# The first microseconds of a fused attention and int8 layer: LN1 steps on VectorE, identity matmuls on TensorE

### What is the reference?

```python
x = x + attn(layernorm(x))       # 16 heads of 16, rope on q and k, softmax, biases on q, k, v, o
x = x + ffn(layernorm(x), rhs)   # rows and columns rounded to int8 by absmax, one 256x256 product
```

### What was edited?

VectorE now adds epsilon to batch 0's variances, and forms the shift from mean and reciprocal root in one instruction; GpSimd does only the power for batch 0. VectorE permutes q's weights between these two steps, and k's after normalising; each permutation waits for its own weights, and TensorE's projections wait for their own permutation. TensorE multiplies the bf16 identity by itself 84 times, into a bank that is not read before it is overwritten, ahead of the first transposes. Later batches do the same work as before, with a counter shifted by one batch. The order in which the loads are issued is the same in both kernels: x on SyncE's queue; wq, wk, tables and biases on ScalarE's.

```diff
@@ -69,6 +69,7 @@
 FIRST, END = LOAD_X + 16, 16 * B
 CONSTS = 5
 ROPE_LOADS, BIAS_LOADS = 16 * 6, 16 * 5
+WARM_UPS = 84
 PER_STACKS = 16 * 4 * len(GROUPS)
 
 def place(b, offset):
@@ -221,11 +222,14 @@
         table_scratch = probs[:, 3, 0, 0:TT]
         ones16 = probs[:, 2, 1, 0:P].bitcast(BF16)
 
-        weights_loaded = sem("weights_loaded")
+        weights_loaded = [sem(f"weights_loaded{n}") for n in range(2)]
         rhs_loaded = sem("rhs_loaded")
         rope_loaded = sem("rope_loaded")
         bias_loaded = sem("bias_loaded")
         first_x = [sem(f"first_x{n}") for n in range(TT)]
+        first_var = sem("first_var")
+        first_rstd = sem("first_rstd")
+        first_shift = sem("first_shift")
         first_ln = sem("first_ln")
         first_xT = sem("first_xT")
         first_xnT_act = sem("first_xnT_act")
@@ -443,27 +447,28 @@
                                         pattern=[[-1, P]], channel_multiplier=1).then_inc(ident_made, 1)
             pool.wait_ge(consts_made, CONSTS)
 
-            def scale_and_shift(b, stats, mv, ln, steps):
+            def scale_and_shift(b, stats, mv, ln, steps, skipped):
 
                 wait(pool, stats, b + 1)
                 nc.gpsimd.tensor_scalar(ln[:, 0, :], mv[:, :, 1], EPS, 1.0, ALU.add, ALU.mult).then_inc(steps, 1)
-                wait(pool, steps, 4 * b + 1)
+                wait(pool, steps, 4 * (b - skipped) + 1)
                 nc.gpsimd.tensor_tensor(ln[:, 1, :], ln[:, 0, :], neg_half[:, :], ALU.pow).then_inc(steps, 1)
-                wait(pool, steps, 4 * b + 2)
+                wait(pool, steps, 4 * (b - skipped) + 2)
                 nc.gpsimd.tensor_tensor(ln[:, 2, :], mv[:, :, 0], ln[:, 1, :], ALU.mult).then_inc(steps, 1)
-                wait(pool, steps, 4 * b + 3)
+                wait(pool, steps, 4 * (b - skipped) + 3)
                 nc.gpsimd.tensor_scalar(ln[:, 3, :], ln[:, 2, :], -1.0, 1.0, ALU.mult, ALU.mult).then_inc(steps, 1)
 
-            def normalise(b, stats, mv, ln, steps, source, target, done):
-
-                scale_and_shift(b, stats, mv, ln, steps)
-                wait(pool, steps, 4 * b + 4)
+            def normalise(b, stats, mv, ln, steps, source, target, done, skipped):
+
+                scale_and_shift(b, stats, mv, ln, steps, skipped)
+                wait(pool, steps, 4 * (b - skipped) + 4)
                 for n in range(TT):
                     last = nc.gpsimd.tensor_scalar(target[:, n, :], source[:, n, :], ln[:, 1, n:n + 1], ln[:, 3, n:n + 1],
                                                    ALU.mult, ALU.add)
                 last.then_inc(done, 1)
 
-            scale_and_shift(0, ln1_stats, mv1, ln1, ln1_rstd)
+            pool.wait_ge(first_var, 1)
+            nc.gpsimd.tensor_tensor(ln1[:, 1, :], ln1[:, 0, :], neg_half[:, :], ALU.pow).then_inc(first_rstd, 1)
             q_whole = qk[:, :, 0, :]
             pool.wait_ge(first_rounded, 1)
             nc.gpsimd.tensor_tensor(q_whole, q_whole, parts[:, 0, 0], ALU.subtract).then_inc(first_rest_q, 1)
@@ -487,10 +492,10 @@
                     nc.gpsimd.memset(wo_lanes, 0.0).then_inc(lanes_zeroed, 1)
                 b = batch_at(s, LN2_APPLY)
                 if b is not None:
-                    normalise(b, ln2_stats, mv2, ln2, ln2_rstd, residual(b), ffn_rows(b), ln2_done)
+                    normalise(b, ln2_stats, mv2, ln2, ln2_rstd, residual(b), ffn_rows(b), ln2_done, 0)
                 b = batch_after_first(s, LN1_APPLY)
                 if b is not None:
-                    normalise(b, ln1_stats, mv1, ln1, ln1_rstd, xn, xn, ln1_done)
+                    normalise(b, ln1_stats, mv1, ln1, ln1_rstd, xn, xn, ln1_done, 1)
                 b = batch_at(s, QUANT_ROUND)
                 if b is not None:
 
@@ -549,7 +554,7 @@
         def _(act):
 
             for n, w in enumerate((wq, wk)):
-                act.dma_start(w_raw[:, n], w.rearrange("(k p) n -> p k n", p=P)).then_inc(weights_loaded, 16)
+                act.dma_start(w_raw[:, n], w.rearrange("(k p) n -> p k n", p=P)).then_inc(weights_loaded[n], 16)
             act.dma_start(cos_sb[:, :], cos).then_inc(rope_loaded, 16)
             act.dma_start(sin_sb[:, :], sin).then_inc(rope_loaded, 16)
             with nc.allow_non_contiguous_dma(reason="biases of 256 numbers, once"):
@@ -725,19 +730,27 @@
                 last = nc.vector.bn_aggr(mv1[:, n, :], bn1[:, n, :])
             last.then_inc(ln1_stats, 1)
 
-            dve.wait_ge(weights_loaded, 16 * 2)
-            for n, w in enumerate((wq_sb, wk_sb)):
+            dve.wait_ge(ln1_stats, 1)
+            nc.vector.tensor_scalar(ln1[:, 0, :], mv1[:, :, 1], EPS, 1.0, ALU.add, ALU.mult).then_inc(first_var, 1)
+
+            def permute(n, w):
+                dve.wait_ge(weights_loaded[n], 16)
                 for k in range(KT):
                     for half in range(2):
                         last = nc.vector.tensor_copy(
                             w[:, k, half, :].rearrange("p (d h) -> p d h", h=H),
                             w_raw[:, n, k, :].rearrange("p (h s d) -> p s d h", s=2, d=HALF)[:, half])
-            last.then_inc(wperm_made, 1)
-
-            dve.wait_ge(ln1_rstd, 4)
+                last.then_inc(wperm_made, 1)
+
+            permute(0, wq_sb)
+            dve.wait_ge(first_rstd, 1)
+            nc.vector.scalar_tensor_tensor(out=ln1[:, 3, :], in0=mv1[:, :, 0], scalar=-1.0, in1=ln1[:, 1, :],
+                                           op0=ALU.mult, op1=ALU.mult).then_inc(first_shift, 1)
+            dve.wait_ge(first_shift, 1)
             for n in range(TT):
                 nc.vector.tensor_scalar(xn[:, n, :], xn[:, n, :], ln1[:, 1, n:n + 1], ln1[:, 3, n:n + 1],
                                         ALU.mult, ALU.add).then_inc(first_ln, 1)
+            permute(1, wk_sb)
             dve.wait_ge(first_xT, 2)
             nc.vector.tensor_copy(xnT[:, 1, :], scoresT[1][:, :]).then_inc(first_xnT_dve, 1)
 
@@ -1044,15 +1057,18 @@
         def _(pe):
             pe.wait_ge(ident_made, 4)
             pe.wait_ge(consts_made, CONSTS)
+
+            for _ in range(WARM_UPS):
+                last = nc.tensor.matmul(shared[:, 0:P], ident16[:, :], ident16[:, :], start=True, stop=True)
             for t in range(TT):
                 pe.wait_ge(first_ln, t + 1)
                 for k in range(KT):
                     last = nc.tensor.transpose(scoresT[k][:, t * P:(t + 1) * P], xn[:, t, k * P:(k + 1) * P], ident[:, :])
                     if t == TT - 1:
                         last.then_inc(first_xT, 1)
-            pe.wait_ge(wperm_made, 1)
             pe.wait_ge(first_xnT_act, 1)
             for which, w in enumerate((wq_sb, wk_sb)):
+                pe.wait_ge(wperm_made, which + 1)
                 for half in range(2):
                     for k in range(KT):
                         if which == half == 0 and k == 1:
```

### Where does the old version spend its time?

One profiled execution on the slowest core, in us unless ns is written; L12 is line 12 of the kernel. 1 busy time (PEld: TensorE's weight loads), 2 busy tenths in 40 slices (PEclk: granted clock), 3 DMA queues, 4 the chain that ended last, 5 costly groups with the idle time before them and its releaser, 6 DMA issues.

```text
span 1116.5 us, 16423 instructions
## 1 busy us (share of the span) xinstructions
PE 1042.3 (93%) x5610; PEld 443.7 (40%) x5610; DVE 854.8 (77%) x1188; ACT 763.5 (68%) x1470; POOL 603.6 (54%) x651
## 2 busy tenths in 40 slices
PE   5369999999999999999999999999999999999986
PEld 3134434444444444444444444444444443432333
DVE  5597677778778777877877788787878778788846
ACT  1147777777677777767777787777777677777661
POOL 2262354646576574647557564756756475653131
PEclk9599999999999999999999999999999999999998
DMA  4312143332424333232334333233433413143011
GB/s 121 126 52 63 30 128 65 107 95 68 104 57 129 78 114 88 84 92 64 118 78 122 85 91 94 62 108 76 131 81 91 112 51 104 50 134 88 21 48 38
DMA packets 95077, 96.24 MB, mean 86 GB/s; under 512 B 15250, under 2 KB 90898, under 8 KB 94994
## 3 DMA queue, kind: packets, MB, share of 16 engines
q1 hardware_dynamic: 91682, 92.31, 30.1%
q10 hardware_dynamic: 3312, 2.89, 0.9%
HBM read 27.00 MB, written 8.88 MB: 32 GB/s over the span
## 4 chain that ended last, share of the span: by engine, by line
PE 76%; DVE 11%; ACT 5%; issue 4%; DMA 2%; SPq 1%; POOL 1%; ACTq 0%; DVEq 0%; POOLq 0%
PE y_acc L1172 20%; PE scoresT L1139 18%; PE scores L1154 15%; PE shared L1123 12%; PE shared L1114 9%; DVE rowmax L850 5%; ACT probs L639 3%; DVE f_amax L914 1%; DVE f L833 1%; PE shared L1080 1%; SPq L328 1%; PE shared L1107 1%; ACT xqT L623 1%; DMA q_stack<-parts 1%; DVE y_recip L903 1%
## 5 line engine op out<-in xcount | busy, mean ns | idle before, releaser
L850 DVE TENSOR_REDUCE rowmax<-scores 128x2 f32<-128x1024 f32 x512 | 618.5, 1219 | 152.0 <-PE scores L1154 149.9
L639 ACT ACTIVATE probs<-scoresT 128x512 f32<-128x512 f32 x1024 | 598.2, 601 | 182.1 <-PE scoresT L1139 168.6
L1139 PE MATMUL scoresT<-q_stack,k_stack 98*128 98x512 bf16 x1024 | 387.5, 384 | 14.9 <-ACT probs L639 11.0
L1154 PE MATMUL scores<-k_stack,q_stack 96*128 96x512 bf16 x1024 | 308.8, 383 | 10.7 <-DVE rowmax L850 7.4
L1172 PE MATMUL y_acc<-probs,v_ones 128*17 128x512 f32 x2016 | 265.3, 598 | 0.2 <-ACT y_quad L665 0.2
L1139 PEld LDWEIGHTS scoresT<-q_stack,k_stack 98*128 98x128 bf16 x1024 | 98.3, 97 | 229.0 <-ACT probs L639 165.2
L1154 PEld LDWEIGHTS scores<-k_stack,q_stack 96*128 96x128 bf16 x1024 | 100.6, 99 | 109.1 <-DVE rowmax L850 12.8
L615 ACT ACTIVATE qk<-shared,bqk 128x256 f32<-128x256 f32 x120 | 57.1, 476 | 59.5 <-PE shared L1114 59.5
L484 POOL TENSOR_TENSOR parts<-qk,parts 128x1024 bf16<-128x1024 f32 x30 | 64.0, 2132 | 58.5 <-ACT parts L653 58.5
L514 POOL TENSOR_TENSOR f<-x,f 128x1024 f32<-128x1024 f32 x14 | 33.6, 2400 | 110.1 <-DVE f L833 110.1
L527 POOL TENSOR_TENSOR parts<-qk,sin_sb 128x512 f32<-128x512 f32 x30 | 38.4, 1280 | 97.0 <-ACT qk L615 97.0
(11 more groups left out here) (157 smaller groups left out, 947.3 us busy)
## 6 DMA issues: line engine op xcount, KB each, us to landing
q_stack<-parts SPq DMA_DIRECT2D x192, 128.0 KB
k_stack<-parts SPq DMA_DIRECT2D x186, 128.0 KB
xn<-in_L_attn_x_dram SPq DMA_DIRECT2D x16, 512.0 KB, 7.9
y_raw<-y_quad SPq DMA_DIRECT2D x120, 64.0 KB
yT<-recips SPq DMA_DIRECT2D x30, 256.0 KB
x<-in_L_attn_x_dram SPq DMA_DIRECT2D x15, 512.0 KB, 4.1
out_dram<-f SPq DMA_DIRECT2D x14, 512.0 KB, 5.1
q_stack<-maxparts SPq DMA_DIRECT2D x128, 4.0 KB, 1.7
```

The costliest lines, as they stand in the source:

```text
L639: nc.scalar.activation(probs[:, h % 8, kt, :], scoresT[kt % 2][:, :], ACT.Exp, scale=SCALE).then_inc(exp_done, 1)
L850: nc.vector.tensor_reduce(rowmax[:, g % 2, col:col + 2], scores[pair][:, :, :], AX.X, ALU.max).then_inc(rowmax_done, 1)
L1139: nc.tensor.matmul(scoresT[kt % 2][:, :], k_stack[:, b % 2, h, kt * P:(kt + 1) * P], q_stack[:, b % 2, h, :], start=True, stop=True).then_ ...
L1154: last = nc.tensor.matmul(scores[pair][:, u, :], q_stack[0:ROWS, b % 2, h, qt * P:(qt + 1) * P], k_stack[0:ROWS, b % 2, h, :], start=True, ...
```

### How long did it take before?

| | before |
|---|---|
| median of 3 runs | 1117.61 us (1117.39 to 1122.47) |
| profiled execution: its time, its span | 1118.32 us, 1116.5 us |
| busy share of the span: TensorE, VectorE, ScalarE, GpSimd | 93%, 77%, 68%, 54% |
| mean granted clock of TensorE | 0.98 |
| chain of work that ended last: TensorE, VectorE, ScalarE | 76%, 11%, 5% |
| first instructions of note: statistics end, normalising starts, first matmul of q | 8.75, 11.89, 14.94 us |

### Faster or slower?

Change in run time: -0.23%.

| | before | changed |
|---|---|---|
| median | 1117.61 us (1116.86 to 1122.47, 15 runs) | 1115.31 us (1113.47 to 1118.08, 15 runs) |
| ratio to before, 95% interval | | 0.9977 (0.9967 to 0.9986) |
| span of the profiled execution | 1116.5 us | 1115.1 us |
| mean granted clock of TensorE in it | 0.980 | 0.978 |

A forecast was written before the change was run, and what follows sets the result against it. The prediction took the kernel as TensorE-bound once its pipeline is full, with batch 0's serial prologue chain delaying everything. Gains of 1.5 + 0.5 + 2.9 = 4.9 us gave 1112.8 us, range 1110.8 to 1116.2.

The forecast's parts named there:

- 3.4 us that were counted for the warm-ups: Prologue, TensorE: warm-up matmuls were to gain 2.9 us on q's projection and about 0.5 us on the transposes.
- Small steps on VectorE: 1.5 us: LN1 of batch 0: with GpSimd left the power alone, normalising starts near 10.4 us instead of 11.89 us, 1.5 us earlier.
- The worry that a start cost would pass from GpSimd's first step to the power: LN1 of batch 0: if GpSimd's 1.25 us first step is largely a start cost, only about 0.5 us is gained.
- q at full pace: 2.9 us, and 0.5 us at the transposes: Prologue, TensorE: warmed up, q's eight matmuls drop from 6.5 to 3.6 us, gaining 2.9 us; transposes gain about 0.5 us.
- They end near 10.5 us, just before they could block a transpose.: Prologue, TensorE: 84 warm-ups start near 2.4 us, cost about 0.1 us each when slow, and end near 10.5 us.
- What follows should move along unchanged.: After q's projection: rope, splitting, stack transfers and the 7.24 us wait shift earlier unchanged, with TensorE idle as long.
- Weight loads that do not overlap, about 1119 us: Prologue, strongest way to a slower end: warm-ups cost 0.2 us each, hold TensorE until about 17 us, ending near 1119 us.
- the whole 4.9 us: Prologue: forecast total gain, 1.5 us from normalising earlier, 0.5 us at the transposes and 2.9 us on q.

### Why was the prediction right or wrong?

**The main cause.** The kernel is faster by 2.3 us (ratio 0.9977, interval 0.9967 to 0.9986) because LN1 of batch 0 is finished earlier, at the head of the chain that ends in the first scores. With VectorE's small steps alone, without the 84 identity matmuls that warm TensorE up, it took 0.9978 of before (0.9967 to 0.9988), as much as the whole change; the warm-ups alone measured 0.9996 (0.9985 to 1.0006). In profiles the first scores start at 46.63 and 44.94 us with the prologue of before, at 43.21 and 42.61 us with the small steps alone, at 44.35 to 45.69 us (three) with the warm-ups alone, and at 41.77 to 43.79 us (four) with both. Most of what the warm-ups were to add did not come. The traces show two reasons: the one trace from which the forecast was counted had the slowest prologue of all, and TensorE's granted clock fell to its lower level again in or behind some of its waits, in which of them differing from execution to execution. In the first profile of the changed kernel the first scores start at 41.77 us instead of 46.63 us, but in the last batch, in a 2.22 us wait for the attention output, the clock fell and read 0.50 from 1068.5 to 1075.3 us, and a lead of 3.72 us shrank to 1.4 us. In a second profile the loss lay in the prologue instead: after a 2.0 us wait behind the warm-ups the clock fell as q's projection began, which took 5.4 us in place of 3.7 us. With the wait of the last batch filled with identity matmuls the changed kernel came to 0.9954 of before on one chip, and on another to 0.9966 where unfilled it had 0.9981: 1.6 to 2.6 us less. The same filling in the kernel before gave 0.9992 (0.9983 to 1.0001), so 0.9 us of it, by the interval up to 1.9 us, may be the filling's own.

**The time and its range.** 1112.8 us was forecast, in 1110.8 to 1116.2 us, as a change within 0.5%; 1115.3 us came. The range held and the sign was right, but the gain was forecast at twice its size. That it held is in part luck: the range reached down to a gain of 1.4 us, which the small steps can bring without any of the 3.4 us that were counted for the warm-ups.

**Small steps on VectorE: 1.5 us.** Right. Normalising started at 10.36 us against 11.89 us; in six profiles with the small steps it started at 10.03 to 10.81 us, in five without at 11.51 to 12.27 us, 1.4 us apart in the mean. Alone, the small steps brought the kernel to 0.9978 (0.9967 to 0.9988) of before, which is 1.3 to 3.7 us. Whether that is more than 1.5 us is not resolved. The worry that a start cost would pass from GpSimd's first step to the power did not come true: the power took 1.09 us, against 1.03 us before.

**q at full pace: 2.9 us, and 0.5 us at the transposes.** The transposes did as forecast: 1.94 us without warm-ups, 1.41 us with them in six of seven profiles. The term of q is the one that was mis-sized, for it was read from one trace at either level of the clock, and both were far ends: 6.5 us without warm-ups and 3.6 us with them. With the prologue of before q took 6.5 and 5.6 us in two profiles, with warm-ups alone 5.1, 5.3 and 6.1 us in three; with the small steps alone 5.8 and 4.7 us in two, with small steps and warm-ups 3.7, 3.7, 5.4 and 5.3 us in four. So warm-ups gained 0.5 us on q in the mean without the small steps and 0.7 us with them, and from the kernel before to the changed one the means differ by 1.5 us, instead of 2.9 us. In time, the warm-ups alone measured 0.9996 (0.9985 to 1.0006): nothing that can be told from noise. On top of the small steps, with the tail's wait filled in both, they are worth the distance from 0.9971 to 0.9954 or 0.9966, 0.5 to 1.9 us, instead of 3.4 us; these intervals overlap (0.9961 to 0.9982 against 0.9942 to 0.9967 and 0.9952 to 0.9979), so the size is rough.

**"They end near 10.5 us, just before they could block a transpose."** Missed, and what was left of the term was mostly lost there. Priced at the slow pace, the 84 matmuls would have run up to the transposes. They got faster while they ran, 0.105 us each in the first 4.64 us and 0.055 us each in the last 2.30 us, took 7.07 us (0.084 us each) and ended at 9.33 us. In the wait that was left, 1.5 to 2.1 us with the small steps and 2.8 to 3.6 us without, TensorE did nothing, and in five of seven profiles with warm-ups the clock fell soon after, at 12.7 to 14.8 us, as q's matmuls ran or were about to. The two in which it held had waits of 1.5 and 1.9 us.

**"What follows should move along unchanged."** This step failed. The wait for the last stack transfer was nearly as forecast, 6.94 us against 7.24 us in the first two profiles (6.22 to 7.84 us in the ten in which this transfer comes last). TensorE's pace did not move along. The times at which the clock rises and falls did not move with the work. In the first profile of the changed kernel it rose to 1.00 at 51.3 us, against 54.7 us before, 3.4 us earlier, while the work was 4.86 us earlier. That cost 0.73 us at once, and in the wait of the last batch, harmless in the trace of before, the clock fell. The shift of the work alone does not decide that: in a second profile of the changed kernel the same wait began at 1066.75 us, in the first at 1066.80 us, and in the second the clock stayed at 1.00 until 1102 us.

The Trainium skill, page "TensorE: Matmul & The Clock Gate", section "Part 1: The HAM clock gate", says that the chip watches TensorE's activity on a schedule that runs freely and does not restart with a kernel, so that one and the same kernel meets the change of clock at different points in different runs. The traces agree: the same 84 matmuls took 6.5 to 7.5 us, and q in unchanged code 5.6 or 6.5 us. A gain that depends on the clock is a spread of times and not one number: executions of the changed kernel took 1113.5 to 1118.1 us.

**Weight loads that do not overlap, about 1119 us.** This did not happen: 84 matmuls with 84 weight loads took 7.07 us in all. At 0.2 us each they would have taken 16.8 us, and held TensorE until about 19 us rather than 17 us.

**What stays open.** How often each of the two low stretches occurs is not known, since only profiled executions show where the clock fell; the others give a mean. Nor does any run show what decides whether it falls in a given wait: with the last batch's wait as it was it fell in two of six profiles, with the wait filled in none of five, which is few. The kernel before has executions of about 1120 us as well, eight of 64, at a mean clock of 0.978 or 0.979, so some loss of this kind may belong to it too. The intervals of the changed kernel with the tail filled and unfilled touch on one pair of chips and overlap on the other, so the 1.6 to 2.6 us that the filling takes off are rough. Whether more warm-ups, enough to close the wait ahead of the transposes, would keep the whole 4.9 us was not tried.

### What carries over to other kernels?

Ahead of counting on warm-up work, find TensorE's waits between it and the work it is meant for: warm-ups that ended 2.8 us or more early gave nothing that could be measured alone. When a prologue gets shorter, look at the clock in the tail as well, because a wait of 2 us there was harmless in one execution and cost 2.3 us in another. And take the size of a clock effect from several executions: two traces of the same prologue differed by 0.9 us in q alone and by 1.7 us at the first scores, and the forecast had been counted from the later one.

### What did the runs show of the hardware?

In a TensorE wait of 2.22 us, between stretches that are busy otherwise, the granted clock fell to 0.50 for 6.8 us in one trace and stayed at 1.00 in another, with the same work on both sides; filled to 0.24 us, the wait saw no fall in any of five traces. The Trainium skill tells, on the page "TensorE: Matmul & The Clock Gate", section "HAM oscillation — how this bites in real kernels", that waits between bursts of matmuls throw TensorE back to its lower clock, and advises to arrange the work so that it stays at the higher one. The traces agree in kind, but the waits in the example there are longer than the 2.22 us that were enough here.

The clock column needs care in a prologue: in the profile of before it read 1.00 from 12.4 to 20.8 us, while q's matmuls, eight of the same shape, took 6.5 us and k's right behind them 3.6 us. Durations decide there.
